# Reordering the output work of a three-layer graph network's last layer on ScalarE, GpSimd and VectorE

**Trace summary.** The page is one execution under the profiler, slowest core; times in us unless marked ns, Lnnn a source line. Parts: engine busy times, 40 slices in busy tenths (PEclk is TensorE's granted clock), DMA queues, the critical chain, the costliest instruction groups (busy, mean ns, idle before and its releaser), DMA issues.

```text
span 2154.0 us, 31040 instructions
## 1 busy us (share of the span) xinstructions
PE 2052.4 (95%) x10342; PEld 1693.0 (79%) x10342; DVE 1748.0 (81%) x2656; ACT 1194.4 (55%) x2485; POOL 1506.4 (70%) x1198
## 2 busy tenths in 40 slices
PE   6778999999999999999999999999999999999991
PEld 4566888888888878888888888888788888888881
DVE  7558798899987688777777777789889999899992
ACT  3434455445444455444444444458877777777775
POOL 2886788888876556555555555468888888788876
PEclk8989999999999999999999999999999999999996
DMA  5346666676666545444444444355655555555542
GB/s 178 135 139 207 225 202 225 220 226 209 209 210 207 176 162 177 150 147 147 147 149 149 149 149 149 124 191 195 214 210 200 192 197 198 188 204 196 189 156 99
DMA packets 180943, 387.46 MB, mean 180 GB/s; under 512 B 20108, under 2 KB 20553, under 8 KB 180783
## 3 DMA queue, kind: packets, MB, share of 16 engines
q1 hardware_dynamic: 142222, 271.80, 36.6%
q0 software_dynamic: 38560, 113.67, 15.8%
HBM read 220.81 MB, written 164.79 MB: 179 GB/s over the span
## 4 chain that ended last, share of the span: by engine, by line
PE 82%; POOL 8%; DVE 4%; issue 4%; ACT 1%; DMA 0%; POOLq 0%; SPq 0%; ACTq 0%; DVEq 0%
PE ps_z L374 67%; PE ps_t L355 8%; PE ps_s L367 5%; POOL y L638 3%; POOL node_found L679 2%; DVE y L762 1%; POOL out L655 1%; PE ps_z L392 1%; POOL rstd L632 1%; DVE o_sb L809 1%; POOL hin L603 1%; POOL orstd L644 1%; DVE hout L767 0%; DVE sumT L716 0%; ACT hT_hi L476 0%
## 5 line engine op out<-in xcount | busy, mean ns | idle before, releaser
L374 PE MATMUL ps_z<-w_hi,hT_hi 128*128 128x512 f32 x1884 | 766.8, 407 | 1.5 <-DVE y L762 1.5
L374 PE MATMUL ps_z<-w_lo,hT_hi 128*128 128x512 f32 x1884 | 750.0, 398 | 0.0
L374 PE MATMUL ps_z<-w_hi,hT_lo 128*128 128x512 f32 x1884 | 747.2, 397 | 0.0
L488 ACT ACTIVATE junk<-ps_z 128x512 f32<-128x512 f32 x471 | 280.8, 596 | 781.7 <-DVE ps_z L754 633.5
L638 POOL TENSOR_TENSOR y<-y,shift 128x1024 f32<-128x1024 f32 (+1 forms) x237 | 573.5, 2420 | 188.6 <-DVE y L762 185.5
L767 DVE SCALAR_TENSOR_TENSOR hout<-hout,slope_less,y 128x1024 f32<-128x1024 f32 (+1 forms) x237 | 427.7, 1804 | 3.6 <-ACT hout L503 3.6
L374 PEld LDWEIGHTS ps_z<-w_hi,hT_lo 128*128 128x128 f32 x1884 | 356.8, 189 | 86.6
L374 PEld LDWEIGHTS ps_z<-w_lo,hT_hi 128*128 128x128 f32 x1884 | 357.6, 190 | 76.3
L374 PEld LDWEIGHTS ps_z<-w_hi,hT_hi 128*128 128x128 f32 x1884 | 358.2, 190 | 75.3 <-DVE y L762 2.0
L632 POOL TENSOR_TENSOR rstd<-veps,minus_half 128x2 f32<-128x2 f32 (+1 forms) x237 | 249.4, 1052 | 238.7 <-ACT veps L494 237.9
L754 DVE TENSOR_TENSOR ps_z<-ps_z,bias_rows 128x512 f32<-128x512 f32 x314 | 215.1, 695 | 211.3 <-PE ps_z L374 202.3
(11 more groups left out here) (127 smaller groups left out, 2213.0 us busy)
## 6 DMA issues: line engine op xcount, KB each, us to landing
h_scratch<-hout SPq DMA_DIRECT2D x156, 512.0 KB
hin<-h_scratch SPq DMA_DIRECT2D x156, 512.0 KB
x_by_slot<-hin SPq DMA_DIRECT2D x78, 512.0 KB
o_sb<-x_by_slot SPq DMA_DIRECT2D x78, 512.0 KB, 3.7
rowtab<-edge_row_table SPq DMA_DIRECT2D x60, 256.0 KB
stage<-in_WrT SPq DMA_DIRECT2D x3, 1024.0 KB
stage<-in_WlT SPq DMA_DIRECT2D x3, 1024.0 KB
hin<-in_x,node_get POOLq DMA_INDIRECT x157
```

What stands on the lines that cost most here:

```text
L374: mm = pe.matmul(acc, a[:, k, :], ww[:, k, :], start=start, stop=stop and k == KC - 1 and a is a_lo)
L488: nc.scalar.activation(junk[j][:], ps_z[u.r2][:, j, :], ACT.Square, accum_out=ssq[u.r2][:, j:j + 1]).then_inc(squared, 1)
```

**Timings so far.**

- time, median of 3 runs: 2154.79 us (2153.3 to 2155.8)
- profiled execution: time, span: 2155.8 us, 2154.0 us
- TensorE busy over the span: 2052.4 us (95%)
- VectorE, GpSimd, ScalarE busy: 1748.0 (81%), 1506.4 (70%), 1194.4 us (55%)
- chain that ended last: TensorE 82%, GpSimd 8%, VectorE 4%
- 1900 to 2100 us: TensorE, VectorE, GpSimd, ScalarE busy: 200.00, 184.94, 161.37, 153.83 us
- 1500 to 1540 us: TensorE, VectorE, GpSimd busy: 37.78, 36.20, 34.68 us

**Computes.**

```python
def _sage_conv(h, src, dst, Wl, bl, Wr):
    msg = h[src]
    s = jax.ops.segment_sum(msg, dst, num_segments=N_NODES)
    cnt = jax.ops.segment_sum(jnp.ones((src.shape[0], 1), h.dtype), dst, num_segments=N_NODES)
    agg = s / jnp.maximum(cnt, 1.0)
    return agg @ Wl.T + bl + h @ Wr.T
...
for Wl, bl, Wr, g, b in params:
    h = residual + _sage_conv(h, src, dst, Wl, bl, Wr)
    h = _layer_norm(h, g, b)
    h = _prelu(h, a_prelu)
    residual = h
return h
...
x = _layernorm(x + _L0_gnn_ref(x, edge_index, ...), axis=-1)
```

**Patch.** In each slot, ScalarE does `out_norm` of unit T-5 ahead of `part` of unit T-2. GpSimd does the output work at the end of the slot, behind `add_shift`, and for units one younger counted by slots: `put_out` of unit T-5 and then `out_root` of unit T-4, where before `out_root` of T-5 and then `put_out` of T-6 came right behind `root`. Its loop is one slot shorter. VectorE does `out_sum` of unit T-3 behind `take_low` of unit T+1 instead of right behind `prelu`.

```diff
--- before.py
+++ after.py
@@ -559,13 +559,13 @@
                     variance(last)
                 if ahead.exists:
                     take_high(ahead)
-                old = Unit(T - 2)
-                if old.exists:
-                    part(old)
                 old = Unit(T - 5)
                 if old.exists:
                     out_norm(old, 0)
                     out_norm(old, 1)
+                old = Unit(T - 2)
+                if old.exists:
+                    part(old)
                 old = Unit(T - 4)
                 if old.exists:
                     out_mean(old)
@@ -658,16 +658,10 @@
 
             pool.wait_ge(nodes_known, 1)
             pool.wait_ge(cols_in, 16)
-            for T in range(-3, UNITS + 7):
+            for T in range(-3, UNITS + 6):
                 last = Unit(T - 1)
                 if last.exists:
                     root(last)
-                old = Unit(T - 5)
-                if old.exists:
-                    out_root(old)
-                old = Unit(T - 6)
-                if old.exists:
-                    put_out(old)
                 for stage_, ahead in ((gather_x, 3), (gather_messages, 3), (find_source, SRC_AHEAD)):
                     u = Unit(T + ahead)
                     if u.exists:
@@ -690,6 +684,12 @@
                         add_diagonal(w)
                 if last.exists:
                     add_shift(last)
+                old = Unit(T - 5)
+                if old.exists:
+                    put_out(old)
+                old = Unit(T - 4)
+                if old.exists:
+                    out_root(old)
             for ring in range(OB):
                 for j in range(2):
                     pool.wait_ge(o_put[ring][j], 16 * len([p for p in range(ring, UL, OB) if len(ORDER[p]) > j]))
@@ -892,13 +892,14 @@
                 old = Unit(T - 3)
                 if old.exists:
                     prelu(old)
-                    out_sum(old)
                 if u.exists:
                     take_sum_low(u, 0)
                     take_sum_low(u, 1)
                 if ahead.exists:
                     carry(ahead, 0)
                     take_low(ahead)
+                if old.exists:
+                    out_sum(old)
                 if last.exists:
                     normal(last)
                 if Unit(T + 3).exists:
```

**Predicted.** It took GpSimd and VectorE to set the pace during layer 3's first 18 plain units, with TensorE nearly always busy in that layer. +14 + 2 - 2.5, about +13 us, gave 2167 us, range 2151 to 2184.

**After the run.** The edit cost 1.2% of the run time.

| | before | after |
|---|---|---|
| time, median | 2154.39 us (2153.3 to 2155.8, 4 runs) | 2181.75 us (2179.12 to 2182.93, 4 runs) |
| ratio, 95% interval | | 1.0122 (1.011 to 1.0135) |
| span of the profiled execution | 2154.0 us | 2178.0 us |
| busy in 1500 to 1540 us: TensorE, VectorE, GpSimd | 37.78, 36.20, 34.68 us | 33.19, 29.13, 31.24 us |
| granted TensorE clock in 1500 to 1540 us | 1.00 | 0.95 |

The account below looks back on a forecast made before the run.

Parts of the forecast that it names:

- main mechanism: Last layer, GpSimd: with puts and output roots behind the shift, it waits out the gain multiply idle, about 1.4 us.
- 14 us among the first plain units of layer 3: First 18 plain units: about 14 have output work, each 1.0 us longer, +14 us once TensorE's lead is spent.
- 2 us in the stretch with edge units: Remaining stretch of layer 3: longer edge units on TensorE and GpSimd's message gathers cover the gain wait, +2 us.
- 2.5 us off in the tail: Tail: the last put need not queue behind the previous unit's put, so up to 2.5 us come back.
- only the first plain units of layer 3 and the tail: Whole kernel: only the last layer and tail can change; within that layer, little expected in the edge-unit stretch, +2 us.
- the size of the longer cycle: GpSimd, first plain units: root to root estimated at 8.5 us instead of 7.50, 1.0 us more a unit.
- The idle time in front of the puts: GpSimd before the change, first plain units: claimed no idle time within its 7.50 us from root to root.
- the number of units: First plain units of layer 3: about 14 of the 18 have output work and take the longer cycle.
- the sign of the tail: Tail: claimed shorter by up to 2.5 us, the last put issued 0.5 us after the normalisation's start.

**Why the prediction was right in its main mechanism and too small in its size.**

The prediction was slower by 13 us (2167 us), added up from 14 us among the first plain units of layer 3, 2 us in the stretch with edge units and 2.5 us off in the tail; the kernel is slower by 27 us (2181.75 us, ratio 1.0122). Between the two profiled executions, 24.0 us apart, these terms are 20.5, 0.16 and +5.8 us; 2.46 us came off ahead of them.

**Main cause.** The two puts of each unit (the indirect stores of its output tiles) stand behind GpSimd's shift and no longer in the time in which it must wait for VectorE's gain multiply. With nothing changed but the puts taken back in front, the changed kernel took 2154.84 us, the time of the kernel before (ratio 1.0005, 0.9995 to 1.0015); with GpSimd's part of the change alone, the kernel before took 2177.81 us (ratio 1.0111); with the output roots taken back and the puts left behind the shift it still took 2176.21 us. In the changed kernel GpSimd goes from root to root in 9.38 us among the first plain units (a root is its first step of a slot, the variance to the power -1/2), and before in 7.50 us, where TensorE needs 6.93 us for a unit.

**Right: only the first plain units of layer 3 and the tail.** The prediction said that the edge groups would give little, +2 us. TensorE's turns moved by 0.16 us over 500 us of them. There each third unit takes TensorE longer: three units take 28.2 us, 9.40 us each, which the cycle of 9.38 us does not exceed, and from 1800 to 2100 us TensorE is busy all 300 us in the changed kernel. GpSimd's message gathers fill the wait, as the prediction had it: in the changed kernel two of them run from 1543.13 to 1545.50 us, and the shift behind them starts at 1545.52 without waiting.

**Wrong: the size of the longer cycle, the term that failed.** The prediction put the cycle at 8.5 us, 1.0 us more, by the 1.4 us of the gain multiply less 0.5 us of a root that is no longer blocked, which is 0.9. Both are there: the wait is 1.52 us, the root went from 1.19 to 0.69 us. Missing were two collisions with VectorE. The prelu, held by GpSimd's shift, ends 1.1 us behind it and so lies over the start of the first put, in nine slots in a row: 1.84 us in place of 1.03. In the same trace two puts right behind a shift, with the prelu already done, took 1.04 and 1.03 us (at 1454.55 and 2111.72 us). And `omove`, GpSimd's small product for the output normalisation, falls beside the output sum that moved on VectorE: 0.69 us in place of 0.20. 1.52 - 0.50 + 0.81 + 0.49 = 2.32 us; less 0.17 us of the second put (1.14 to 0.97) and 0.39 us of the idle time in front of the first put (0.54 to 0.15) this is 1.76 us, and 1.88 us are measured (9.38 - 7.50). The idle time in front of the puts, 0.54 and 0.30 us in each cycle before, the prediction had counted as none. With GpSimd's part of the change alone the collision has another shape and nearly the same price: there the shift takes 3.38 us, and the cycle is 9.31 us. No run takes the collisions away and leaves the wait, so how the 1.88 us divide is read from the durations in the traces and not shown by a run of its own.

The Trainium skill, page "SBUF — State Buffer", section "SBUF: two separate sides", says that VectorE and GpSimd share a port pair as an exclusive lock, where the second instruction waits for the whole of the first, and that a VectorE operation with two SBUF inputs takes part in this against a GpSimd operation that reads SBUF. The traces agree for the two engines' arithmetic: beside the shift the prelu takes 3.14 us and not 1.28, and the output sum of the kernel before took 3.1 us and not 0.69.

**Wrong the other way: the number of units.** The prediction counted about 14 units at the longer cycle. In the changed kernel only nine cycles in a row take 9.37 to 9.39 us (roots from 1457.86 to 1542.28), 16.3 us more than the same nine before, and some 4 us more come from the cycles just ahead of them. So the first plain units cost 20.5 us where the prediction had 14; 14 units at 1.88 us would have been 26 us. The two errors cancel in part.

**Wrong: the sign of the tail.** The prediction took up to 2.5 us off, since the last put need not queue behind the put of the unit before, and would start 0.5 us after the last normalisation does. That step held in part: it starts 1.61 us after it and no longer 3.13 us, 1.5 us less. What it left out is that the last four units, with no edge unit among the final three, run at a longer cycle of GpSimd too: the last four roots come 9.22, 8.96 and 8.90 us apart, where before the last three came 8.46 and 7.95 us apart. The root of the very last unit comes 24.7 us after TensorE's last turn and before 18.6 us, and its normalisation 47.2 us and not 39.9. The tail is 5.8 us longer, 7.3 us by the later normalisation less those 1.5 us. With only the puts taken back in front it was 1.35 us shorter than before. In the run that had GpSimd's old order for the first 20 units alone, the tail was 5.7 us longer and the first plain units 7.0 us slower.

**What the total hides.** With GpSimd's order put back, ScalarE's and VectorE's moves still cost 6.8 us (2160.61 us, ratio 1.0034); VectorE's alone cost 2.4 us (ratio 1.001). The costs do not add up: GpSimd's part alone gave 24.0 us, the two others together 6.8 us, all three 27.4 us. And with these two moves in force, one part of the GpSimd change is a gain: with only the puts taken back in front and the output roots left behind the shift the kernel took 2154.84 us, 5.8 us less than with both back in front. How the ScalarE part comes to its share was not isolated.

**What to carry to other kernels.**

When an engine must wait for another one's answer within a slot, the place right behind the question is worth the length of the answer, here 1.52 us: work put there is covered up to that length, and moved behind the answer it is paid for where this engine sets the pace. Price a reorder by the whole cycle of the engine that paces the stage, with what each moved instruction will newly run beside (here on VectorE, at a price of 1.30 us a unit), and read the tail as a short copy of the stage it resembles. A longer cycle costs nothing where the units of the bottleneck engine are on average as long.

**What the runs showed of the hardware.**

- Among the first plain units, before and after, a put's issue on GpSimd took 0.97 to 1.04 us where VectorE's prelu, with two SBUF inputs, was not at work at its start, 1.11 to 1.16 us where the prelu lay over its first 0.3 us, and 1.82 to 1.84 us where it lay over its first 0.9. It is the start that counts: in the kernel before, the prelu began 0.35 us after the first put of a slot and lay over the rest of it, and the put took 1.03 us. In the tail of that kernel it began 0.11 us ahead of the put in two cases, and the put took 2.07 and 2.08 us, so the trace had the price on show before the change.
- Even an operation on 128x2 elements is not safe beside VectorE: among the first plain units `omove` took 0.19 to 0.20 us with no such operation beside it and 0.69 to 0.74 us beside an output sum.
- TensorE's granted clock was 1.00 (2.4 GHz) in 1500 to 1540 us of the kernel before. In the changed kernel, where the engine waited 0.40 and 1.64 us in a unit, it fell to 0.50 (1.2 GHz) in 1498 to 1500 us and was back at 1.00 from 1502 us; a product took 0.63 us there and 0.40 us behind. It cost nothing: that unit took 10.31 us (1494.30 to 1504.61) and the next 8.46, together the two cycles of 9.38 that GpSimd sets.
